# First three items of the layer pipeline in the loop's order on every engine, row sums of the last group in bank 5, two down products ahead of the attention

### What does this kernel compute?

```python
x = _layernorm(x + causal_linear_attention(x))
x = _layernorm(x + moe(x))                     # combined = sum of 8 returned rows, plus shared expert
# encoder, applied to sqrt(128)*x + position embedding
for i in range(4):
    h = _layernorm(x, ln1_s, ln1_b)
    q, k, v = h @ Wq + bq, h @ Wk + bk, h @ Wv + bv       # 16 heads of 8
    qp, kp = elu(q) + 1, elu(k) + 1
    kv, ksum = einsum("bshd,bshm->bhmd", kp, v), sum(kp, axis=1)
    attn = einsum("blhd,bhmd,blh->blhm", qp, kv, 1 / (einsum("blhd,bhd->blh", qp, ksum) + 1e-6))
    x = x + (attn @ Wo + bo)
    h = _layernorm(x, ln2_s, ln2_b)
    x = x + relu(h @ W1 + b1) @ W2 + b2                   # 128 -> 512 -> 128
x = _layernorm(x + _layernorm(x, lnf_s, lnf_b))
x = _layernorm(x + mixture_of_depths(x))
```

### Which lines change?

On all four engines the lists in `fill` are put in another order: the one in which the loop's slots have the same steps. The row sums of the last group go to bank 5 in place of bank 1. Waits that protect a bank or buffer follow the new order. In the loop, two of the sixteen products of `down` (the first two of the first tile) go ahead of `attend`, and `down` is written over pieces in place of tiles. No arithmetic changes.

```diff
...
                 pe.wait_ge(sem("ht_ready"), n + 1)
-                if k >= GROUPS - 1:
+                if k >= 2:
                     pe.wait_ge(sem("mid_ready"), n - 1)
-                elif k:
-                    pe.wait_ge(sem("mid_ready"), n)
                 pe.matmul(bank[2][:], w_qkv[:, 0:P], B["ht"][:, g], start=True, stop=True).then_inc(sem("q1_mm"), 1)
...
                     pe.wait_ge(sem("relu_ready"), FFB * (n - 2))
-                elif k == 2:
-                    pe.wait_ge(sem("relu_ready"), 2)
                 elif k == 0:
...
                 pe.wait_ge(sem("kp_ready"), n + 1)
-                if k >= 2:
+                if k >= 1:
                     pe.wait_ge(sem("mid_ready"), n)
...
                 pe.wait_ge(sem("at_ready"), n + 1)
-                if k < 2:
-                    pe.wait_ge(sem("q1_ready"), n + 1)
-                elif k < ITEMS - 1:
+                if k < ITEMS - 1:
                     pe.wait_ge(sem("q1_ready"), n + 2)
...
                 pe.wait_ge(sem("h2_ready"), n + 1)
-                if k == 0:
-                    pe.wait_ge(sem("ht_ready"), n + 2)
-                elif k < ITEMS - 2:
+                if k < ITEMS - 2:
                     pe.wait_ge(sem("ht_ready"), n + 3)
...
                     elif f == 0:
-                        pe.wait_ge(sem("z_ready"), 2 * (n + (3 if k else 2)))
+                        pe.wait_ge(sem("z_ready"), 2 * (n + 3))
                     elif f == 2:
...
-            def down(n, k, g, l, tiles=range(GT)):
-                if 0 in tiles:
+            ALL_DOWN = [(t, f) for t in range(GT) for f in range(FFB)]
+            EARLY = 2
+
+            def down(n, k, g, l, pieces=ALL_DOWN):
+                if pieces[0] == (0, 0):
                     pe.wait_ge(sem("sw_then_down_in"), 16 * (l + 2))
-                    pe.wait_ge(sem("relu_ready"), FFB * (n + 1))
                     pe.wait_ge(sem("x_ready"), GROUPS + n)
-                for t in tiles:
-                    for f in range(FFB):
-                        mm = pe.matmul(bank[5][:, P * t:P * t + P],
-                                       B["relu"][:, g % 2, f, P * t:P * t + P], w_down[:, P * f:P * f + P],
-                                       start=(f == 0), stop=(f == FFB - 1))
-                if GT - 1 in tiles:
+                if pieces[0][0] == 0:
+                    pe.wait_ge(sem("relu_ready"), FFB * n + max(f for t, f in pieces) + 1)
+                for t, f in pieces:
+                    mm = pe.matmul(bank[5][:, P * t:P * t + P],
+                                   B["relu"][:, g % 2, f, P * t:P * t + P], w_down[:, P * f:P * f + P],
+                                   start=(f == 0), stop=(f == FFB - 1))
+                if pieces[-1] == ALL_DOWN[-1]:
                     mm.then_inc(sem("down_mm"), 1)
...
                 turn_norm1(t, k, g)
+                down(t - 3, k - 3, (g - 3) % GROUPS, layer_of(l, k, 3), ALL_DOWN[:EARLY])
                 attend(t - 1, k - 1, (g - 1) % GROUPS)
-                down(t - 3, k - 3, (g - 3) % GROUPS, layer_of(l, k, 3), (0, 1))
+                down(t - 3, k - 3, (g - 3) % GROUPS, layer_of(l, k, 3), ALL_DOWN[EARLY:2 * FFB])
                 project(t, k, g, layer_of(l, k, 0))
...
                 turn_norm2(t - 2, k - 2, (g - 2) % GROUPS)
-                down(t - 3, k - 3, (g - 3) % GROUPS, layer_of(l, k, 3), (2, 3))
+                down(t - 3, k - 3, (g - 3) % GROUPS, layer_of(l, k, 3), ALL_DOWN[2 * FFB:])
                 output(t - 1, k - 1, (g - 1) % GROUPS, layer_of(l, k, 1))
...
                 sum_rows(2 * GT + 2, 1, 2)
+                sum_kv(0, 0, 0)
                 sum_rows(2 * GT + 3, 1, 3)
-                sum_kv(0, 0, 0)
                 attend(0, 0, 0)
+                pe.wait_ge(sem("base_ready"), GROUPS)
+                sum_rows(3 * GT, 5, 0)
+                turn_norm1(1, 1, 1)
                 turn_attention(0, 0, 0)
+                project(1, 1, 1, 0)
+                sum_rows(3 * GT + 1, 5, 1)
                 output(0, 0, 0, 0)
-                turn_norm1(1, 1, 1)
-                sum_rows(3 * GT, 1, 0)
-                project(1, 1, 1, 0)
-                sum_rows(3 * GT + 1, 1, 1)
+                sum_kv(1, 1, 1)
+                sum_rows(3 * GT + 2, 5, 2)
+                sum_rows(3 * GT + 3, 5, 3)
+                attend(1, 1, 1)
+                turn_norm1(2, 2, 2)
+                project(2, 2, 2, 0)
+                turn_attention(1, 1, 1)
                 turn_norm2(0, 0, 0)
-                sum_rows(3 * GT + 2, 1, 2)
-                sum_rows(3 * GT + 3, 1, 3)
-                sum_kv(1, 1, 1)
-                attend(1, 1, 1)
                 up(0, 0, 0, 0)
-                turn_attention(1, 1, 1)
-                turn_norm1(2, 2, 2)
                 output(1, 1, 1, 0)
-                project(2, 2, 2, 0)
...
                 apply_norm1(1)
+                norm1_columns(1, 1, 0)
                 attention_columns(0, 0)
-                norm1_columns(1, 1, 0)
+                exp_q(1, 1, 1, 0)
                 begin_x(2)
-                exp_q(1, 1, 1, 0)
                 exp_k(1, 1, 1)
-                norm2_columns(0, 0, 0)
                 apply_norm1(2)
-                relus(0, 0, 0, (0, 1))
-                begin_x(3)
-                relus(0, 0, 0, (2, 3))
-                attention_columns(1, 1)
                 norm1_columns(2, 2, 0)
                 exp_q(2, 2, 2, 0)
+                begin_x(3)
+                attention_columns(1, 1)
+                norm2_columns(0, 0, 0)
                 exp_k(2, 2, 2)
+                relus(0, 0, 0)
                 apply_norm1(3)
...
                 add_bo(1, 1, 0)
+                pool.wait_ge(sem("x_ready"), 3)
+                add_last_bias(0)
+                scale_shift_early("norm1", 2)
                 norm_rstd(pool, "norm2", 0, 0)
+                add_last_bias(1)
+                scale_shift_early("combine", 3)
+                pool.wait_ge(sem("h2_ready"), 1)
                 add_b2(0, 0, 0)
-                add_last_bias(0)
-                add_last_bias(1)
-                scale_shift_early("norm1", 2)
-                scale_shift_early("combine", 3)
+                pool.wait_ge(sem("x_ready"), 4)
                 add_bo(2, 2, 0)
...
                 v.wait_ge(sem("rows_summed"), 11)
-                return add_to_base(3, 0, GT, bank3(1))
+                return add_to_base(3, 0, GT, bank3(5))
...
                 combine_stats(2, k)
-                residual1(0, 0)
-                stats_norm2(0, 0)
-                apply_norm2(0, 0)
                 features(1, 1, 0)
                 features_k(1, 1)
+                residual1(0, 0)
                 begin_state(2)
                 stats_norm1(2, 2, shifted=True)
-                k = collect_fourth()
                 mask_kv(1, 1)
-                combine_stats(3, k)
+                stats_norm2(0, 0)
+                combine_stats(3, collect_fourth())
                 divide(1, 1)
-                residual1(1, 1)
+                apply_norm2(0, 0)
+                features(2, 2, 0)
                 begin_state(3)
                 stats_norm1(3, 3, shifted=True)
-                features(2, 2, 0)
                 features_k(2, 2)
+                residual1(1, 1)
```

### Where does the old version spend its time?

One profiled execution on the slowest core, in us unless ns is written; L12 is line 12 of the kernel. 1 busy time (PEld: TensorE's weight loads), 2 busy tenths in 40 slices (PEclk: granted clock), 3 DMA queues, 4 the chain that ended last, 5 costly groups with the idle time before them and its releaser, 6 DMA issues.

```text
span 634.5 us, 13052 instructions
## 1 busy us (share of the span) xinstructions
PE 563.6 (89%) x4715; PEld 471.2 (74%) x4715; DVE 427.5 (67%) x1330; ACT 250.6 (39%) x472; POOL 317.6 (50%) x313
## 2 busy tenths in 40 slices
PE   6988786579999999999998797999999999998880
PEld 4777663469999999998957684777777777776650
DVE  4579778993444444444347875788878888878793
ACT  3134247002333333333331334443444544446754
POOL 4863410787777777777760343333333333335331
PEclk9999899778999999999999988899999999999996
DMA  8990001124988999988349400000000100000001
GB/s 288 413 399 22 9 26 34 39 56 141 290 282 282 279 271 289 284 271 281 113 132 397 182 1 1 14 6 19 17 12 4 33 12 4 17 18 1 2 1 67
DMA packets 29568, 79.45 MB, mean 125 GB/s; under 512 B 7104, under 2 KB 12096, under 8 KB 29264
## 3 DMA queue, kind: packets, MB, share of 16 engines
q1 hardware_dynamic: 23088, 65.66, 30.1%
q0 software_dynamic: 6432, 13.16, 7.1%
HBM read 62.57 MB, written 16.25 MB: 124 GB/s over the span
## 4 chain that ended last, share of the span: by engine, by line
PE 69%; DVE 19%; issue 4%; DMA 4%; ACT 1%; POOL 1%; SPq 1%; DVEq 0%; POOLq 0%; ACTq 0%
PE bank L816 17%; PE bank L1001 10%; PE bank L991 8%; PE bank L826 8%; PE bank L921 4%; PE bank L897 4%; DVE arena L1780 3%; PE bank L912 2%; PE bank L967 2%; PE bank L947 2%; DVE stats L267 2%; PE bank L575 2%; DMA ring<-returned_rows 2%; PE bank L796 1%; PE bank L810 1%
## 5 line engine op out<-in xcount | busy, mean ns | idle before, releaser
L282 POOL TENSOR_TENSOR rstd<-veps,minus_half 128x4 f32<-128x4 f32 x52 | 58.8, 1130 | 179.2 <-DVE veps L275 174.9
L816 PE MATMUL bank<-hidden,ring 128*128 128x160 f32 x768 | 117.4, 303 | 1.4 <-DVE hidden L1854 1.4
L816 PEld LDWEIGHTS bank<-hidden,ring 128*128 128x128 f32 x768 | 108.6, 194 | 1.8 <-DVE hidden L1854 1.8
L1866 DVE TENSOR_TENSOR hidden<-bank,hidden 128x480 f32<-128x480 f32 x64 | 42.1, 657 | 97.7 <-ACT hidden L1250 97.7
L1482 POOL DMA_INDIRECT returned_rows<-x1t,scatter_all x80 | 79.7, 996 | 25.8 <-issue 20.3
L1250 ACT ACTIVATE hidden<-bank 128x480 f32<-128x480 f32 x64 | 36.5, 570 | 89.8 <-PE bank L816 89.8
L1475 POOL DMA_INDIRECT arena<-dispatch_rows,gather_all x50 | 53.1, 1061 | 29.2 <-DVE scatter_all L1812 14.1
L1001 PE MATMUL bank<-ring,arena 128*128 128x128 f32 x512 | 63.8, 279 | 1.4 <-issue 1.4
L826 PE MATMUL bank<-hidden,ring 128*128 128x160 f32 x384 | 62.7, 299 | 0.5 <-DVE hidden L1866 0.5
L1001 PEld LDWEIGHTS bank<-ring,arena 128*128 128x128 f32 x512 | 59.7, 193 | 3.6 <-issue 2.4
L1315 ACT ACTIVATE arena<-bank,layer_cols 128x512 f32<-128x512 f32 x64 | 43.8, 686 | 38.7 <-PE bank L991 38.7
(11 more groups left out here) (234 smaller groups left out, 1078.2 us busy)
## 6 DMA issues: line engine op xcount, KB each, us to landing
ring<-in_ew SPq DMA_DIRECT2D x64, 576.0 KB, 5.1
returned_rows<-zeros SPq DMA_DIRECT2D x16, 512.0 KB, 14.9
arena<-returned_rows SPq DMA_DIRECT2D x6, 512.0 KB, 13.4
hidden<-returned_rows SPq DMA_DIRECT2D x4, 512.0 KB, 5.1
ring<-returned_rows SPq DMA_DIRECT2D x4, 512.0 KB, 8.8
ring<-in_l1w SPq DMA_DIRECT2D x8, 256.0 KB, 2.6
returned_rows<-x1t,scatter_all POOLq DMA_INDIRECT x80, 4.4
shared<-in_xr SPq DMA_DIRECT2D x1, 1024.0 KB, 8.5
```

What stands on the lines that cost most here:

```text
L282: pool.tensor_tensor(rstd[:, s, :], veps[:, s, :], minus_half[:], ALU.pow).then_inc(sem(f"rstd{which}_ready"), 1)
L816: mm = pe.matmul(bank[2 * (n % 2) + part][:, CAP * f:CAP * f + CAP], ring[:, n % RING, P * (FB * part + f):P * (FB * part + f) + P], E["xt ...
L1866: v.tensor_tensor(E["prod"][:, n % 2, :], bank[2 * (n % 2)][:, 0:FB * CAP], E["silu"][:, n % 2, :], ALU.mult).then_inc(sem("prod_g_ready"), 1)
```

### How fast was the old version?

| | before |
|---|---|
| time, median of three | 636.77 us (634.41 to 638.76) |
| time of the profiled execution | 636.27 us |
| its span in the profile | 634.5 us |
| TensorE (PE) busy | 563.6 us, 89% |
| VectorE (DVE) busy | 427.5 us, 67% |
| GpSimd (POOL) busy | 317.6 us, 50% |
| ScalarE (ACT) busy | 250.6 us, 39% |
| chain that ended last | PE 69%, DVE 19%, issue 4%, DMA 4% |

### What happened to the run time?

Change in run time: -1.4%.

| | before | after |
|---|---|---|
| time, median | 637.52 us, 4 runs (634.41 to 638.76) | 627.47 us, 4 runs (625.92 to 628.11) |
| ratio | | 0.9857, 95% interval 0.9821 to 0.9893 |
| profiled execution, its span | 636.27 us, 634.5 us | 628.11 us, 626.3 us |

The medians themselves lie 10.05 us apart. The prediction was 628.5 us.

What follows compares the result with a forecast made beforehand. TensorE was taken to bound the loop, nothing the fill throughout; 7.5 us in the fill and 0.7 us in the loop, together 8.2 us off 636.77, gave 628.5 us, between 625 and 633.5 us.

Steps and rivals of the forecast that it cites:

- Idle of TensorE in the fill: Between item 0's attention and the loop's first slot, TensorE's 10.1 us of idle shrinks to about 4 us.
- The clock: In the fill, of what lower TensorE clocks (0.74 and 0.87) stretched, 1.4 us comes back.
- The collision: In the fill, VectorE's second norm took 3.99 us beside GpSimd's additions, against 1.10 us; those 2.9 us were counted as gone.
- The loop: Two down products ahead of the attention close about 0.1 us a slot; 0.7 us counted in the sum.
- The other side: Strict order makes TensorE wait for VectorE, clock stays low into the loop: 639 us; no chance of its own given.

Runs made afterwards that it cites:

- that later half of the reordering alone: Kernel before with extra TensorE products and GpSimd's list changed, plus the new order behind `attend(1)` only (`project(2)` ahead of `turn_attention(1)` and `up(0)`): 629.38 us, ratio 0.9898.

### Why was the prediction right, and which terms were mis-sized?

The kernel became 9.1 us faster (ratio 0.9857, interval 0.9821 to 0.9893); the forecast was 628.5 us and the time 627.47 us. The main cause is the fill of the layer pipeline, the hand-written list of the first three items: from its first transposes to the second slot of the loop it took 60.55 us before and 51.18 us after, 9.37 us less, which the runs split, with the causes removed one after the other in the old order, into 4.2 us for TensorE's clock, 1.6 us for a collision of GpSimd with VectorE, and 3.6 us left for waits that the new order took away.

- **Idle of TensorE in the fill: right in kind, too large.** The forecast was that 10.1 us of idle between the first attention and the loop would shrink to about 4 us, by 6.1 us. The 10.1 us were read from 358.00 us on and so held the wait of 1.36 us ahead of that attention; between the two events the idle was 8.79 us, and it went to 4.50 us, by 4.3 us (4.6 us from the first transposes on). The waits went where the forecast put them: with the projections of item 2 ahead of the up products, VectorE's wait of 5.29 us for the output product of item 1 gave way to 1.74 us for the projection and 0.66 us for the output product. In a kernel with the old order otherwise, the clock held at full and the collision gone, that later half of the reordering alone took 2.4 us off. The first half adds 1.2 us by difference to the changed kernel; no run has it alone. Idle is not path, though: part of it went with the collision and not with the order.
- **The clock: the most mis-sized term.** The step was "of what the lower clocks (0.74 and 0.87) stretched, 1.4 us comes back", with no working beside it. TensorE's busy time for the same products fell by 4.00 us between the first attention and the loop (27.25 to 23.25 us), and by 1.01 us in the loop's first slot. Extra products that nobody reads, 34 of them, put where TensorE idled in the old order, kept the granted clock at 1.00 and took 4.2 us off the same length (632.54 us, ratio 0.9924). The two means were enough for a better figure: 0.26 of 9.13 us busy and 0.13 of 8.82 us busy are about 3.5 us of stretching (an estimate from the rows before). The forecast let less than half of it come back, but most of the slow products lay on the path: the extra products alone took 2.8 us off the two stretches from the first attention to the loop. I also counted nothing for the loop's first slot, which takes 13.4 us at full clock in the old order and took 14.67 us. In the changed kernel it is the row sums between `sum_kv(0)` and `attend(0)` and behind it that hold the clock there: with two of them moved out of those gaps, it fell to 0.50 behind idles of 1.35 and 0.89 us, and 2.4 us of the gain were gone (629.75 us), 1.85 us of them as busy time of TensorE for the same products. What holds the clock behind the second attention in the new order was not tested.
- The Trainium skill, "TensorE: Matmul & The Clock Gate", Part 1, says that the throttled clock of 1.2 GHz is the default and that activity releases it. The traces agree in part: in the old order there are stretches at 0.50 behind idle, and none where extra products filled the gaps; but with GpSimd's list changed alone the clock stayed at 1.00 behind a wait of 2.88 us.
- **The collision: right in kind, too large.** The forecast took the whole 2.9 us between 3.99 us and 1.10 us as off the path. With GpSimd's additions held back alone, VectorE's four instructions took 1.11 us, but only 0.9 us reached the second attention, since the projection and the row sums then set it. With the clock held at full as well, those products come earlier and the same edit is worth 1.6 us. The two causes shield each other.
- The Trainium skill, "GPSIMD Engine Reference", Key points, says that GpSimd shares its SBUF interfaces with VectorE and contends with some of its instructions. The trace agrees: VectorE's norm, begun at 371.84 us, ended at 375.83 us, 0.34 us behind the last of three GpSimd additions.
- **The loop: about right.** The forecast gave 0.7 us to the two early down products. (It took 13.50 us, the width of its cut, for a slot; a slot took 13.42 us.) They took 0.45 us off the twelve slots behind the first (161.07 to 160.62 us in the traces); with them put back, the time is 628.32 us, ratio 0.9856, no different from the changed kernel's.
- **The other side did not come.** The rival was that VectorE would hold TensorE up and the clock stay low into the loop, for 639 us. VectorE is busy 10.66 of 12.57 us behind the second attention, but the clock was 1.00 all through.

That the sum of 8.2 us was close to 9.1 us is in part luck, since errors cancelled: the clock gave 4.2 us and not 1.4 us; idle fell by 4.3 us and not 6.1 us, and of the 2.9 us of the collision, counted within that idle, 1.6 us arrived.

Two things stay open. With GpSimd's list changed alone, the clock also held behind the second attention and into the loop, worth 2.7 us, though TensorE idled there nearly as in the kernel before (4.97 of 14.43 us against 4.68 of 15.82 us); so in the old order it is not sure that the clock falls at all three places in every edit or run. The executions of the kernel before point the same way: of sixteen beside the experiments, the two shortest (633.2 and 633.4 us) had mean clocks of 0.963 and 0.962, the two longest (636.6 us) 0.956 and 0.958. And the split of the 9.37 us depends on the order in which causes are removed: clock first gives 4.2, 1.6 and 3.6 us. Each of these is read from one trace a run; the times say 4.8 us (3 to 7 us) for the first.

### What carries over to other kernels?

Where TensorE idles in short pieces, read the granted clock in cuts of two to four us as well as over a stage, multiply what it lacks by the busy time, and compare its busy time for the same products on both sides of the idle; independent products (here the row sums) are worth more inside the gaps than beside them (2.4 us here), where they fill the wait and can keep the clock. Give a waiting engine the work of the next item ahead of the result of the last one. Before a shortened instruction is counted in full, look for what would set the next step in its place.

### What was not expected of the hardware?

- Short gaps stood ahead of the fall of the granted clock to 0.50: in the kernel before 1.36 us and then 1.78 us, with products between them (the clock fell near 364.0 us, within the second), and 1.35 and 0.89 us with two row sums moved out of the gaps of the new order. Gaps don't decide alone: with GpSimd's list changed, TensorE idled 2.88 us at one stretch ahead of the loop, and the clock stayed at 1.00.
- The fill got 4.2 us shorter by giving TensorE 34 more products.
- VectorE's four instructions of 128x128 took 3.99 us while GpSimd ran three additions of 128x512, and 1.11 us without; VectorE's additions with one input in a bank, 128x512 as well, kept their 0.69 us beside a running GpSimd addition (373.64 us in the run with GpSimd's list changed, whose `add_b2(0)` ran from 373.38 us).
